# Splitting an exponential per PSUM bank, and moving a LayerNorm behind the second half of an FFN

### Which function is being tuned?

```python
x = L0_attn_a_in_features                      # (8, 4096, 1024) float32
x = x + attn_a(layernorm(x))                   # one head of width 1024, causal softmax
x = x + ffn(layernorm(x))
x = x + attn_b(layernorm(x))                   # 16 heads of width 64, causal softmax, own LayerNorm
x = x + ffn(layernorm(x))

# attn_b
att = softmax(where(causal, q @ k.T / 8, -inf)); y = x + (att @ v).heads @ Wo
y = layernorm(y, eps=1e-3) * gamma + beta

# ffn: 1024 -> 64, then 64 small networks of 16 hidden units, then 64 -> 1024
s = x @ Win + bin_;  h = relu(s[..., None] * W1 + b1)
g = einsum('btmh,mh->btm', h, W2) + b2;  out = g @ Wout + bout
```

### Which lines change?

In `phase_1b` the calls of `ffn_part1a` and `ffn_part2` change places. In `phase_2b` the exponential of 1024 columns becomes two of 512, one for each head, each waiting for its own score matmul, and each score matmul waits for the exponential of its own bank. The branches of `sc_stats`, which was always false, and the waits on `ctx_pl`, which was always zero, are removed and put nothing else in the program.

```diff
             attn_part(qs, dve_pre, post_kc0=hook)
-            Pc = xpairs[qs % 2]
-            ffn_part1a([Pc[0][:, :], Pc[1][:, :]])
             Pp = xpairs[(qs - 1) % 2]
             ffn_part2([Pp[0][:, :], Pp[1][:, :]], (qs - 1) * QS1, xs1,
                       sm["s_stx"])
             ctx_evac[0] = DVE.n
             pair_dve[(qs - 1) % 2] = DVE.n
+            Pc = xpairs[qs % 2]
+            ffn_part1a([Pc[0][:, :], Pc[1][:, :]])
...
-                    p.wait("tensor", SC, exp_done.get(half, 0))
...
+                    pe_hh = {}
                     for hh in range(2):
                         bank = pb[2 * half + hh]
+                        p.wait("tensor", SC, exp_done.get((half, hh), 0))
                         p.op("tensor", lambda e_, b=bank, hh=hh, ks=kslots[ksl], koff=koff, pr=pr: e_.matmul(
                             b.ap()[:, :], ks[hh * 64:(hh + 1) * 64, koff:koff + 128],
                             qb2[hh * 64:(hh + 1) * 64, pr, :],
                             start=True, stop=True, tile_position=(hh * 64, 0)), PE)
-                    p.wait("scalar", PE)
-                    if pos % 3 == 0:
-                        p.wait("scalar", sm["s_cst"])
-                    p.op("scalar", lambda e_, ap=AP2[pos % 3], half=half: e_.activation(
-                        ap[:, :, :],
-                        psQ.ap()[:, half * 1024:(half + 1) * 1024], AF.Exp,
-                        bias=negC.ap()[:, 1:2]), SC)
-                    exp_done[half] = SC.n
+                        pe_hh[hh] = PE.n
+                    for hh in range(2):
+                        p.wait("scalar", PE, pe_hh[hh])
+                        if pos % 3 == 0 and hh == 0:
+                            p.wait("scalar", sm["s_cst"])
+                        p.op("scalar", lambda e_, ap=AP2[pos % 3], half=half, hh=hh: e_.activation(
+                            ap[:, hh, :],
+                            psQ.ap()[:, half * 1024 + hh * 512:half * 1024 + (hh + 1) * 512],
+                            AF.Exp, bias=negC.ap()[:, 1:2]), SC)
+                        exp_done[(half, hh)] = SC.n
                     exp_at[kc] = SC.n
```

More of the change, by code:

```diff
@@ L805, in ln2_stats @@
         p.wait("vector", SC, _st_sc.get(0 if st is None else 1, 0))
[L806 to L821, removed]
+        for i, x in enumerate(x_aps):
+            p.wait("vector", DVE)
+            p.op("vector", lambda e_, x=x, i=i, stv=stv: e_.scalar_tensor_tensor(
+                junk_ap, x, 1.0, x, ALU.mult, ALU.mult,
+                accum_out=stv[:, 2 + i:3 + i]), DVE)
+            p.op("vector", lambda e_, x=x, i=i, stv=stv: e_.reduce_sum(
+                stv[:, i:i + 1], x, axis=AXX), DVE)
         p.wait("vector", DVE)
@@ L844, in ln2_stats, with ln2_affine @@
                 stv[:, 6 + i:7 + i], -1.0, ALU.mult, ALU.mult), DVE)
-    def ln2_affine(i, x_ap, lnx_ap, st=None, eng="vector"):
+    def ln2_affine(i, x_ap, lnx_ap, st=None):
         stv = stat.ap() if st is None else st
[L848 to L853, removed]
         p.wait("vector", DVE)
@@ L936, in ffn_part1a @@
         lnfA, lnfB = ffn_state["lnfA"], ffn_state["lnfB"]
-        sc = bool(ffn_state.get("sc_stats"))
-        p.wait("scalar" if sc else "vector", PE, ffn_state["lnf_pe"])
+        p.wait("vector", PE, ffn_state["lnf_pe"])
         ln2_stats(x2_list, LN_EPS, lnfA[:, :])
[L940 to L951, removed]
+        ln2_affine(0, x2_list[0], lnfA[:, :])
+        ffn_state[("aff", 0)] = DVE.n
+        ln2_affine(1, x2_list[1], lnfB[:, :])
+        ffn_state[("aff", 1)] = DVE.n
     def ffn_part1b():
@@ L957, in ffn_part1b @@
             ffn_state["tb"] ^= 1
-            p.wait("tensor", ffn_state.get("aff_sem", DVE), ffn_state[("aff", stt)])
+            p.wait("tensor", DVE, ffn_state[("aff", stt)])
             p.wait("tensor", DVE, ffn_state.get(("tbrel", tbk), 0))
@@ L1026, in phase_1b @@
         ffn_state["sc_relu"] = True
-        ffn_state["sc_stats"] = False
         ffn_state["h2"] = YT[:, 0:256]
@@ L1186, in phase_2b @@
         ctxn_dve = [0]
-        ctx_pl = [0]
         opj23_free = [0]
@@ L1262, in emit_av @@
                             p.wait("tensor", DVE, ctxn_dve[0])
-                            p.wait("tensor", PL, ctx_pl[0])
                         h = 2 * pr + hh
```

### What did one profiled run look like?

One profiled execution on the slowest core, in us unless ns is written; L12 is line 12 of the kernel. 1 busy time (PEld: TensorE's weight loads), 2 busy tenths in 40 slices (PEclk: granted clock), 3 DMA queues, 4 the chain that ended last, 5 costly groups with the idle time before them and its releaser, 6 DMA issues.

```text
span 5292.8 us, 45827 instructions; the slowest of 8 cores (5251.1 to 5292.8 us)
## 1 busy us (share of the span) xinstructions
PE 3382.5 (64%) x14380; PEld 1277.4 (24%) x14380; DVE 1684.3 (32%) x3093; ACT 1945.4 (37%) x2677; POOL 521.2 (10%) x916
## 2 busy tenths in 40 slices
PE   1157777567777857777555555666667677677762
PEld 1022222334444522222111111111111121121210
DVE  3222221342222143443124444333333223222226
ACT  0012223222221212222334343554546556556750
POOL 1100000000000000100122111110101110101010
PEclk9978888767887868888756666777777787788875
DMA  8633333211110023333200101001110110110100
GB/s 206 188 105 123 130 116 106 68 60 40 40 41 29 29 97 135 125 135 120 79 27 29 38 31 38 14 27 44 38 36 20 36 38 23 39 40 26 33 22 24
DMA packets 219359, 343.27 MB, mean 65 GB/s; under 512 B 88755, under 2 KB 119475, under 8 KB 219126
## 3 DMA queue, kind: packets, MB, share of 16 engines
q1 hardware_dynamic: 140198, 242.80, 14.0%
q0 software_dynamic: 25552, 80.76, 4.5%
q10 hardware_dynamic: 53376, 16.78, 1.3%
HBM read 260.60 MB, written 75.50 MB: 64 GB/s over the span
## 4 chain that ended last, share of the span: by engine, by line
PE 42%; DVE 18%; ACT 18%; issue 10%; DMA 8%; POOL 3%; DVEq 1%; SPq 0%; ACTq 0%; POOLq 0%
ACT arena_b L1297 9%; PE psQ L684 9%; PE psQ L1093 5%; PE pc L724 5%; PE pc L1266 4%; ACT k_sb L1297 4%; PE psQ L1290 3%; PE pc L1083 2%; POOL arena_b L1306 2%; PE psQ L1342 2%; DVE stat L820 2%; PE psQ L1347 2%; DVE arena_b L817 1%; DVE k_sb L817 1%; DVE stat L569 1%
## 5 line engine op out<-in xcount | busy, mean ns | idle before, releaser
L1297 ACT ACTIVATE arena_b<-psQ,negC 128x1024 bf16<-128x1024 f32 x792 | 864.5, 1153 | 451.0 <-PE psQ L1290 400.1
L684 PE MATMUL psQ<-arena_b 128*128 128x512 bf16 x2048 | 573.6, 434 | 144.7 <-ACT arena_b L700 50.4
L1266 PE MATMUL pc<-arena_b,v_sb 128*65 128x512 bf16 x1584 | 551.0, 433 | 101.9 <-POOL arena_b L1306 101.6
L1290 PE MATMUL psQ<-arena_b 64*128 64x512 bf16 x1528 | 345.7, 443 | 298.4 <-ACT arena_b L1297 199.5
L1353 DVE COPY arena_f<-psQ 64x512 f32<-64x512 f32 x64 | 43.7, 683 | 1387.0 <-PE psQ L1342 1387.0
L1297 ACT ACTIVATE k_sb<-psQ,negC 128x1024 bf16<-128x1024 f32 x360 | 417.1, 1159 | 21.2 <-PE psQ L1290 21.0
L1093 PE MATMUL psQ<-arena_b,k_sb 128*128 128x256 bf16 x2176 | 328.6, 304 | 42.6 <-ACT arena_b L1098 35.6
L1306 POOL TENSOR_SCALAR_AFFINE_SELECT arena_b<-arena_b 128x512 bf16<-128x512 bf16 x352 | 207.7, 617 | 1132.4 <-ACT arena_b L1297 1127.4
L724 PE MATMUL pc<-arena_b 128*128 128x512 bf16 x1024 | 253.9, 414 | 96.1 <-DMA arena_b<-wvB_s 49.7
L684 PEld LDWEIGHTS psQ<-arena_b 128*128 128x128 bf16 x2048 | 202.9, 107 | 464.2 <-issue 323.4
L691 ACT ACTIVATE arena_b<-psQ 128x512 bf16<-128x512 f32 x256 | 152.7, 597 | 434.3 <-PE psQ L684 205.1
(11 more groups left out here) (173 smaller groups left out, 4245.7 us busy)
## 6 DMA issues: line engine op xcount, KB each, us to landing
arena_f<-x SPq DMA_DIRECT2D x64, 512.0 KB, 6.1
arena_f<-xs SPq DMA_DIRECT2D x64, 512.0 KB, 4.9
arena_b<-wkT_s SPq DMA_DIRECT2D x16, 1024.0 KB, 8.0
arena_b<-wqT_s SPq DMA_DIRECT2D x16, 1024.0 KB, 6.9
arena_b<-wvT_s SPq DMA_DIRECT2D x16, 1024.0 KB, 6.6
xs<-arena_f POOLq DMA_DIRECT2D x32, 512.0 KB, 3.6
arena_b<-wkB_s SPq DMA_DIRECT2D x16, 1024.0 KB, 7.4
arena_b<-wqB_s SPq DMA_DIRECT2D x16, 1024.0 KB, 7.5
```

Of the source, the lines that this page charges most:

```text
L684: p.op("tensor", lambda e_, b=bank, ws=wslot, dc=dc, ec=ec: e_.matmul(b.ap()[:, :], wbuf[:, ws, dc % 4, ec * 128:(ec + 1) * 128], lnxT[:, ...
L1266: p.op("tensor", lambda e_, hh=hh, kc=kc, h=h, att=att, pos=pos, kcnt=kcnt: e_.matmul(pb[4 + hh].ap()[0:65, :], v_sbB[:, kc, h, :], att, s ...
L1290: p.op("tensor", lambda e_, b=bank, hh=hh, ks=kslots[ksl], koff=koff, pr=pr: e_.matmul(b.ap()[:, :], ks[hh * 64:(hh + 1) * 64, koff:koff + ...
L1297: p.op("scalar", lambda e_, ap=AP2[pos % 3], half=half: e_.activation(ap[:, :, :], psQ.ap()[:, half * 1024:(half + 1) * 1024], AF.Exp, bia ...
```

### How long did it take before?

| | before |
|---|---|
| median of 3 runs (lowest, highest) | 5290.45 us (5287.95, 5347.21) |
| profiled execution: its own time, its span | 5294.32 us, 5292.8 us |
| busy share: PE, ACT, DVE, POOL | 64%, 37%, 32%, 10% |
| line 1297, the exponential of `phase_2b`: 792 + 360 instructions | 864.5 + 417.1 us |
| chain that ended last: PE, DVE, ACT, issue | 42%, 18%, 18%, 10% |

### What did the forecast say?

ScalarE was taken to set the pace in attention B inside a head pair at full clock. The sum was 5290 + 86 + 10 - 48 = 5338 us; predicted 5335 us, range 5265 to 5400.

### What happened to the run time?

Run time went up by 1.8%.

The changed kernel took 5391.91 us (median of 10 runs, 5367.21 to 5528.91) against 5289.2 us (median of 10 runs, 5284.31 to 5381.23) before. The ratio is 1.0183, with a 95% interval of 1.016 to 1.0206: slower by some 97 us. Some executions of every kernel here ran at a lower granted clock and longer; the ratios leave them out, and where an experiment's median is pulled by them its undisturbed executions are quoted.

A forecast was written before the change was run, and what follows sets the result against it.

The forecast's parts named there:

- the fixed part of an exponential, paid twice a tile: Attention B at full clock: 0.57 us per 512-column exponential, so a split tile costs 1.14 us, 0.14 us more.
- which tiles ScalarE paces: Attention B: of 1152 tiles, 256 masked go at GpSimd's pace and 280 at TensorE's; about 616 remain, +86 us.
- The ends of the head pairs: Attention B: 10 us added for the 64 pipeline fills and drains.
- The gain in attention A: Block boundaries: LayerNorm behind the old FFN's end, transposes about 3.2 us earlier, over 15 blocks -48 us.
- The way in which the time could have ended faster: Attention B: 512-column exponentials start as fast as half a wide one, the split is free, only -48 us remain: 5240 us.
- The wait that the split was to shorten: Attention B: TensorE's wait for its bank, shortened by the split, was not what ended last; no size given.

The follow-up runs named there:

- the exchange alone: Against the changed kernel, the exponential is again one of 1024 columns and only the two FFN calls change places; ratio to before 0.9894, undisturbed 5229.3 to 5241.3 us.

### Why the prediction named the right causes and the wrong size

The forecast was 5335 us (5338 by its sum) with a range of 5265 to 5400 us; the kernel took 5391.91 us. The forecast difference was +48 us by its sum, the measured one about +97 us, twice as much. Each term had the right sign, and all were off the same way. That the time still lies in the range is owed to the width of the range.

**The main cause: the fixed part of an exponential, paid twice a tile.** Where ScalarE sets the pace, the median distance between tiles in long head pairs (core 1) was 1.005 us with one exponential of 1024 columns, 1.157 us with two of 512, and 1.464 us with four of 256: 0.152 us for one more instruction, 0.307 us for two more again. The prediction said 1.14 us for the split tile, a price of 0.14 us, from two widths of the trace of before; that held within 0.02 us. With the split alone, and the order in attention A as before, the kernel took 5409.9 to 5417.9 us where the kernel before took about 5275 us on the same chip. In the changed kernel this is attention B's growth from 2539.9 to 2675.3 us.

**The step that failed most: which tiles ScalarE paces.** The prediction took off 256 masked tiles and 280 early ones, five in each head pair that has unmasked tiles, because at half clock TensorE would pace them; 616 tiles at 0.14 us were left, 86 us. The term was 107 us. The 480 tiles of the long stretches cost 72.8 us and the 416 early ones 34.0 us. The count of tiles at half clock was nearly right: on core 1, 252 unmasked exponentials began at half clock. That half clock makes TensorE the pace of all of them was wrong. Of the 416 early intervals only 147 were longer than 1.055 us; the other 269 already went at ScalarE's 1.005 us or close to it, the first ones of a pair at half clock too, since their scores had been made ahead. So 749 tiles paid the 0.152 us, 114 us, and the 147 slow intervals gave some 7 us back. The prediction's own example pair shows it: five exponentials at half clock, and two intervals of 1.50 and 1.53 us among them.

**The ends of the head pairs** were the second term that was too small. For the fill and drain of 64 pairs 10 us had been allowed, and it was some 29 us on core 1. The first exponentials cost 9.6 us by themselves, 0.15 us each. The masked tails cost 11.7 us: the last exponential lies on the chain exponential, mask, value matmul, normalisation, and is 1.27 us long as two pieces where it was 1.11 us. Another 7.4 us came up before the next pair; that piece differs by more than this from core to core, and its cause is open.

**The gain in attention A** was forecast as 3.2 us at each of 15 boundaries, 48 us. It was 42 us, 888.9 to 846.6 us, and with the exchange alone attention A took 847.1 us. The mechanism is as said: the next block's first two score tiles run under the LayerNorm. The size held too: from the last attention additions to the transposes a boundary shrank by 3.15 us (median of the cores). But only 14 boundaries have an older FFN to change places with; at the first, the distance stayed 10.98 us. That makes 44 us. Against it, the transposes now always ran at half clock, behind a wait of some 5.5 us, and took 1.87 us at each of the 14 in place of 1.51 us on average, 5 us in all. The small rest is not explained.

The sum is then 107 + 29 - 42 = 94 us.

**The rival that the trace suggests and the runs refute.** The split also gave each score matmul its own wait. Before, the two matmuls of a tile ran side by side and the value matmuls started 0.32 us after the first of them; now it was 0.60 us, and TensorE's busy time rose by 227 us. With both made to wait for the second exponential, they ran side by side again and TensorE's busy time fell to 3373.6 us, but the kernel still took 5410.8 us in its profiled execution and attention B 2670.1 us (2675.3 us in the changed kernel, 2539.9 us before). TensorE only fills the time that ScalarE leaves it: in the changed kernel the second score matmul started 0.14 us after the end of the exponential that it waited for (median of the long stretches, core 1). The Trainium skill, TensorEngine Tiling (Array Packing), section Key Properties, says that different tiles of the array can work in parallel. The kernel before agrees: its two score matmuls started 0.006 us apart and lasted 0.37 us each, and the next matmul started 0.32 us after the first.

**The way in which the time could have ended faster**, exponentials of 512 columns that cost half a wide one, did not occur: two cost 1.157 us, one wide one 1.005 us. The Trainium skill, ScalarE: Activation LUTs, section What ACT_TABLE_LOAD costs, gives 280 ns + 0.833 ns a column for an ACTIVATE with a pointer bias, and an overlap of some 93 ns between neighbours. The slope agrees: the shortest durations here were 1106 ns at 1024, 679 ns at 512 and 466 ns at 256 columns, 0.83 ns a column. The fixed part is smaller here: 253 ns for one alone. In an undisturbed sequence an estimate from these two figures of the Trainium skill is 280 - 93 = 187 ns, above the 152 ns measured, and the measurement decides.

The wait that the split was to shorten also shows in the traces. TensorE's wait for a free bank ahead of the scores was a wait for ScalarE as the slower engine: before the change the score matmuls started 0.15 us after the end of the exponential (median of the long stretches, core 1). An earlier release of half a tile cannot help when the releasing engine is itself the pace and gets more to do.

### What carries over to other kernels?

Before cutting an instruction into pieces for a finer hand-over, find who sets the pace at full clock. If it is the engine whose instruction is cut, every piece adds its fixed part (0.15 us for an exponential here) to every tile, and an earlier hand-over gives nothing back. Count the tiles at that pace by their intervals over the whole trace, and not by the clock: here 269 of 416 early intervals went at ScalarE's pace, some of them at half clock. And do not read the bottleneck from the chain or the busy time alone: a follower whose work is spread out can look busier without having become the limit.

### What was not expected of the hardware?

- Exponentials back to back start a little faster than they finish. Before the change they started 0.997 us apart while score matmuls came 1.005 us apart, and the length of one grew from 1106 ns to 1348 ns within a head pair. In the changed kernel two exponentials ended at 4773.48 and two others three tiles later at 4776.95, 1.157 us a tile, while their starts, 4772.08 and 4775.50, were 1.140 us apart. The pace is read from the ends; I had read it from the starts, which made the estimate of 1.14 us for a split tile 0.017 us short.
- A later wait of the second score matmul shows up as busy time of TensorE. The pair started 0.006 us apart before and 0.30 us apart in the changed kernel, and the records of the two (0.37 to 0.39 us each) then cover more time, 220 us in all. Nothing in the busy row says that the second one had been waiting for ScalarE; its start against the end of the exponential does.
- The exchange saved 3.15 us of waiting at a boundary and put the transposes at half clock at all 14 of them (1.87 us, where it had been 1.06 to 1.91 us).
